# Moving w1's first two half loads from SyncE's queue to ScalarE's, ahead of its table load

### What is the reference?

```python
B, N, C = 4096, 48, 48            # z: (4096, 48) integers below 48
HD1, HD2, NRD = 512, 256, 2
oh = one_hot(z, C).reshape(B, N * C)
x = relu(bn(oh @ w1.T + b1))      # 2304 -> 512
x = relu(bn(x @ w2.T + b2))       # 512 -> 256
for i in range(NRD):              # residual blocks, 256 -> 256 -> 256
    h = relu(bn(x @ rw1[i].T + rb1[i]))
    x = relu(bn(h @ rw2[i].T + rb2[i]) + x)
y = (x @ wout.T + bout).reshape(-1)
```

### Which lines change?

ScalarE issues the two half loads of w1's first chunk, as its first instructions, in front of the Sqrt that brings in its table. SyncE no longer issues them; its other issues keep their order. Semaphores, tiles and shapes are the same.

```diff
@@ block.sync
             sp.dma_start(z_rows[:, :], z_t).then_inc(z_in, 16)
-            for i, cols in enumerate(FIRST_LOADS):
-                sp.dma_start(w1_raw[:, 0, cols], w1_t[:, 0, cols]).then_inc(w1_first_in[i], 16)
             for i in range(1, len(W1_LOADS)):
                 load_w1(i)
             sp.dma_start(vectors[:, :, :], bn_vectors).then_inc(vectors_in, 16)
@@ block.scalar
-
+            for i, cols in enumerate(FIRST_LOADS):
+                act.dma_start(w1_raw[:, 0, cols], w1_t[:, 0, cols]).then_inc(w1_first_in[i], 16)
             nc.scalar.activation(table_probe[:, :], nc.const_aps.tensor(0.0, [1, 1], F32), ACT.Sqrt)
```

### Where does the old version spend its time?

How to read it: one execution, slowest core, us unless ns; L and a number is a source line. 1 busy time by engine, 2 the same in 40 slices (tenths; PEclk the granted TensorE clock), 3 DMA queues, 4 the chain that set the end, 5 groups by cost and what they waited for, 6 DMA issues and landing times.

```text
span 64.0 us, 729 instructions; the slowest of 8 cores (63.2 to 64.0 us)
## 1 busy us (share of the span) xinstructions
PE 60.2 (94%) x261; PEld 46.9 (73%) x261; DVE 30.1 (47%) x61; ACT 26.2 (41%) x50; POOL 1.3 (2%) x7
## 2 busy tenths in 40 slices
PE   5989599999999999999999999999999999999970
PEld 1227288888888888888888888888888888888410
DVE  3646399999999999996400000000000045005500
ACT  5333466195584700001000566141355455664570
POOL 6200000000000000000000000000000000000000
PEclk9999999999999999999999999999999999999999
DMA  0797999999999961000000000000000000000000
GB/s 0 195 154 200 314 298 302 338 303 299 315 315 353 330 261 44 0 10 0 0 0 0 0 0 0 0 0 0 0 10 0 0 0 0 0 0 0 0 0 1
DMA packets 1945, 6.47 MB, mean 101 GB/s; under 512 B 484, under 2 KB 742, under 8 KB 1814
## 3 DMA queue, kind: packets, MB, share of 16 engines
q1 hardware_dynamic: 1942, 6.43, 33.4%
HBM read 6.43 MB, written 0.00 MB: 100 GB/s over the span
## 4 chain that ended last, share of the span: by engine, by line
PE 84%; DMA 8%; SPq 2%; ACT 2%; issue 1%
PE fc_ps L190 49%; PE fc_ps L245 16%; PE even_ps L245 11%; DMA w_raw<-w_t 8%; PE odd_ps L245 5%; PE odd_ps L282 1%; PE fc_ps L282 1%; SPq L161 1%; ACT w_hi L304 1%; ACT y_row L339 1%; SPq L159 1%
## 5 line engine op out<-in xcount | busy, mean ns | idle before, releaser
L190 PE MATMUL fc_ps<-onehot,w_hi 128*128 128x512 f32 x72 | 21.3, 395 | 1.0 <-ACT w_hi L304 0.7
L190 PE MATMUL fc_ps<-onehot,w_lo 128*128 128x512 f32 x72 | 21.0, 392 | 0.0
L190 PEld LDWEIGHTS fc_ps<-onehot,w_hi 128*128 128x128 f32 x72 | 13.3, 188 | 4.3 <-issue 0.9
L190 PEld LDWEIGHTS fc_ps<-onehot,w_lo 128*128 128x128 f32 x72 | 13.5, 188 | 3.0
L359 DVE TENSOR_TENSOR w_lo<-w_raw,w_hi 128x512 fp32r<-128x512 f32 (+1 forms) x21 | 12.7, 612 | 1.6 <-ACT w_hi L304 1.0
L417 DVE SCALAR_TENSOR_TENSOR presum<-even_ps,bn_scale,x 128x256 f32<-128x256 f32 x4 | 1.8, 484 | 24.2 <-PE even_ps L245 24.2
L304 ACT ACTIVATE w_hi<-w_raw 128x512 fp32r<-128x512 f32 x17 | 9.6, 623 | 6.6 <-DMA w_raw<-w_t 6.6
L351 DVE TENSOR_SCALAR onehot<-even_ps,cats 128x512 fp32r<-128x512 f32 x12 | 9.0, 749 | 0.8 <-PE even_ps L260 0.8
L290 ACT ACTIVATE h<-fc_ps,bn_shift,bn_scale 128x512 f32<-128x512 f32 x4 | 3.1, 778 | 7.9 <-PE fc_ps L190 7.9
L332 ACT ACTIVATE x<-presum,bn_shift 128x256 f32<-128x256 f32 x8 | 3.8, 508 | 4.0 <-DVE presum L417 4.0
L351 DVE TENSOR_SCALAR onehot<-odd_ps,cats 128x512 fp32r<-128x512 f32 x6 | 4.5, 756 | 0.0
(11 more groups left out here) (45 smaller groups left out, 29.2 us busy)
## 6 DMA issues: line engine op xcount, KB each, us to landing
w_raw<-w_t SPq DMA_DIRECT2D x4, 768.0 KB, 11.7
dense_w<-dense_t SPq DMA_DIRECT2D x1, 1536.0 KB, 17.6
w_raw<-w_t SPq DMA_DIRECT2D x3, 256.0 KB, 5.2
w_raw<-w_t SPq DMA_DIRECT2D x1, 512.0 KB, 6.6
w_raw<-w_t SPq DMA_DIRECT2D x2, 128.0 KB, 3.0
z_rows<-z_t SPq DMA_DIRECT2D x1, 96.0 KB, 2.0
vectors<-bn_vectors SPq DMA_DIRECT2D x1, 35.0 KB, 14.7
y<-y_row SPq DMA_DIRECT2D x2, 1.0 KB
```

Source lines behind the costliest of these rows:

```text
L190: return nc.tensor.matmul(fc1_ps[m][:, :], w[:, k, cols], onehot[:, k % SLOTS, :], start=first, stop=last)
```

### What were the times without the change?

| what | value |
|---|---|
| time, median of 3 runs | 66.49 us (65.85 to 67.46) |
| profiled execution, its own time | 65.9 us |
| profiled execution, span of the slowest core | 64.0 us |
| spans of all eight cores | 63.2 to 64.0 us |
| TensorE (PE) busy | 60.2 us, 94% of the span |
| VectorE (DVE) busy | 30.1 us, 47% |
| ScalarE (ACT) busy | 26.2 us, 41% |
| read from HBM by one core | 6.43 MB |
| granted TensorE clock | 1.000 on every core |

### What was expected?

The prediction took TensorE's unbroken matmuls from 8.04 us as the bound and the 0.68 us wait before them as the ceiling; less about 0.2 us, a gain of 0.45 us, giving 66.0 us, range 65.3 to 66.9 us.

### What happened to the run time?

Run time went up by 2.2%.

The changed kernel is slower: 67.58 us median (67.41 to 67.77, 4 runs) against 66.19 us for the kernel before (65.85 to 67.46, 4 runs), a ratio of 1.0223 with a 95% interval of 1.0189 to 1.0256. The time lies outside the predicted range. That it is slower is clear of the noise; whether by more than 2%, the interval leaves open.

A forecast was written before the change was run, and what follows sets the result against it.

The forecast's parts named there:

- From 8.04 us TensorE alone, so only what comes before it can move the end: From 8.04 us to the last store only TensorE's unbroken matmuls count; the gain is at most what comes off that start.
- The second chunk's load is issued at 1.17 instead of 2.09 us: On SyncE's queue, two issues of 0.41 and 0.42 us go; w1's second chunk was estimated to land 0.3 to 0.9 us earlier.
- These 0.68 us: TensorE's wait for ScalarE's copy after two fillers ending at 7.36 us, taken as the most the change could gain.
- The table load pushed back costs nothing: On ScalarE, table load moves from 0.73 to about 1.6 us, done about 3.1, before the first copy at 3.38; no cost.
- 0.1 to 0.2 us for a later onehot: Deduction at the first chunk's start, because the indices share the engines with the first half load sooner.
- The forecast's way to a slower kernel: Half loads, moving with indices and second chunk, delay the indices over 1 us; onehot and all matmuls shift, about 67.0 us.

### Why was the prediction wrong?

The forecast was a gain, 66.0 us; the changed kernel took 67.58 us, against 66.19 us for the kernel before. The main cause of the loss: the change makes the indices' load land 0.7 us later (2.8 against 2.1 us after its issue, the middle of eight cores), and in the gap TensorE falls idle before its clock has risen. Its six warm-up products end at 3.50 us, and the spreading of the indices, the first products on real data, now starts only at 3.75 to 4.30 us in place of 3.36 to 3.53 us (one core 4.18 us). On four of the eight cores TensorE stays idle 0.70 to 0.81 us, and its clock doesn't rise in time: it works most or all of the first chunk at 0.43 us a product instead of about 0.23. Two more warm-up products in the changed kernel close the gap and bring it from 67.58 to 66.36 us (from 2.2% to 0.7% over the kernel before, measured each time beside it). The opposite test agrees: the kernel before with nothing but the indices used 0.7 us later took 67.96 us against 65.87 us, and with the gap then filled by two more products 66.27 us. The idle time does not hit every core (with 0.54 to 1.04 us of it on all eight, three were unharmed), and what decides which was not found.

Between the slowest cores of the two traces (1 before, 5 after) the sum closes. The first chunk's products start at 5.70 instead of 4.86 us (+0.84). From there to the second chunk's first product it takes 4.13 us instead of 2.50 us of work and 0.68 us of waiting (+1.63 for the lower pace, -0.68 for the wait that is gone). That makes +1.79 us, and the second chunk's product starts at 9.83 instead of 8.04 us. A further 0.2 us goes in its first products, and the spans differ by 2.0 us. Core 5 by itself lost more, 2.3 us: before, its second chunk's product started at 7.67 us.

Point by point:

- "From 8.04 us TensorE alone, so only what comes before it can move the end": held. The 136 products took 31.20 against 31.37 us.
- "The second chunk's load is issued at 1.17 instead of 2.09 us": held. It was copied at 5.35 to 5.48 us on the four fast cores, where before the copies began at 6.27 to 7.26 us; on the four slow ones the copy stood behind that of the late second half and began at 7.25 to 7.80 us. The gain it was to bring, TensorE's wait of 0.68 us, is indeed gone from the chain.
- "These 0.68 us", the wait for ScalarE's copy of the second chunk, "are the ceiling": true of the one core that was read. On the others the second chunk began at 7.27 to 7.73 us already, so less was to be had.
- "The table load pushed back costs nothing": held. It ended at 2.94 us and the first copy waited for its data until 3.81 us, on core 5.
- "0.1 to 0.2 us for a later onehot", the whole price set on the indices' sharing DMA engines with loads issued sooner: this is the step that failed. The first product on the onehot came 0.84 us later, and the effect on the clock, 1.63 us, was left out of the sum altogether. In the kernel before, the six warm-up products end at 3.50 us and the spreading starts at 3.36 us: the margin between the two was nil, and that row should have been priced.
- The forecast's way to a slower kernel was that the half loads hold up the indices by over 1 us and all products shift with them, to 67.0 us. It had the indices' delay right and the step from there to the time wrong: 0.7 us was enough, because the lateness was not what cost most. In the kernel before, a delay of 0.7 us costs 2.1 us with the gap open and 0.4 us with it filled.
- Unforeseen and smaller: the second half load lands at 6.84 to 7.38 us on four cores, although it was issued sooner. Put alone into the kernel before (issued behind the second chunk), such lateness makes 67.08 us, with up to 1.07 us of waiting. In the changed kernel the lower pace hides most of it; it shares, in parts not told apart, the 0.7% (0.5 to 1.0%) that stays when the warm-up is longer. Late indices alone, with the longer warm-up, leave 0.6% (0.3 to 0.8%).

That TensorE begins at a lower clock and that activity lifts it is also what the Trainium skill says (TensorE: Matmul & The Clock Gate, section "What's actually happening": "the default state is throttled, and activity releases the throttle"). The runs agree: the warm-up starts its products 0.43 us apart, and later ones take 0.23.

On the loads, the Trainium skill (DMA: Bandwidth & Descriptors, section "Issuing engines are not separate DMA queues") says that DMAs of different issuing engines run on the same 16 DMA engines and interleave, so that a second issuer saves only the time of issuing. The runs agree, and add a price: 0.9 us of SyncE's time was saved, and the 96 KB that everything waits for landed 0.7 us later. The half loads alone account for a part: with them early and SyncE's other loads held back until the indices had landed, the indices took 2.5 us to land. What SyncE's earlier loads do alone no run shows.

### What carries over to other kernels?

Before loads are issued sooner, ask which transfer the first work waits for and what now travels beside it: here the first small load landed 0.4 us later when only two half loads were issued beside it from another engine, and 0.7 us later when the loads behind it moved up too. Where TensorE is kept busy ahead of its first data to raise its clock, look at the margin between the last filler and the first real product on every core; when a change moves that data, move the filler with it. In a program whose slowest core counts, read all cores: here half of them showed no harm, and one core's wait overstated the gain. And look in the trace whether an edit moved what it was meant to move: with the table load put in front of ScalarE's two issues, the loads still went out at 0.80 us.

### What did the runs show of the hardware that was not expected?

- The granted clock stood at 1.000 on every core of every trace, also where products took 0.43 us instead of 0.23 for some 4 us. The pace of equal products is the surer reading.
- The same idle stretch hits some cores and not others: with 0.54 to 1.04 us of it on all eight cores, five worked at the lower pace up to 8.9 to 9.8 us, and three were at the full pace by 5.7 us at the latest. In the kernel before, the pace rose between about 3.5 and 6.0 us; one of its cores was idle for 0.68 us as well and was at the full pace from 4.18 us.
- Loads issued sooner can land later: the second half load, issued about 0.5 us earlier and on a queue of its own, was copied at 6.84 to 7.38 us on four cores and at 4.93 to 5.07 us on the other four. In each of the pairs 0 and 1, 2 and 3, 4 and 5, 6 and 7 of this profiled execution one core was late and one was not. With SyncE's other loads held back until the indices had landed, the copy had started by 5.19 us on all eight, so the lateness went with those loads beside it; why it falls on one core of a pair was not tried.
- ScalarE's DMA issues, placed behind its table load in the program, did not wait for it: they went out at 0.80 us, with the table load under way from 0.73 to 2.01 us. The other way round the table load did wait, and started at 1.65 us, behind both issues.
